# Order of queues and slots around the window attention: convolution halves, last tiles' transposes, one unit's store, first qkv products

### What does this kernel compute?

```python
x = x + 0.5 * ffn(layernorm(x))      # shared part, and 2 of 8 experts for each row
x = x + attention(layernorm(x))
x = x + 0.5 * ffn(layernorm(x))

# ffn: shared = (silu(x @ sw1.T) * (x @ sw2.T)) @ sw3.T, hidden size 2048
#      routed = the two experts of highest sigmoid score, hidden size 256 each
# attention, two branches of 8 channels, windows of 1x8 and of 8x1 tokens:
lepe = conv_depthwise_3x3(v) + cb
attn = softmax(q * scale @ k.T)
out = attn @ v + lepe
att = concatenate([x1, x2]) @ proj_w + proj_b
tok = tok + layernorm(att) * ln_w + ln_b
```

### What does the change do?

Four orders are changed, and no arithmetic. The first of a unit's four qkv pieces goes from position 2 to position 3 of its slot. The second half of a unit's convolution is done in the same slot as the first where the unit's merge lies in the slot behind it (or earlier), and a slot later otherwise, as before. SyncE issues the transposes of tiles 28 to 31 ahead of the stores of the tiles normalised in that slot. Where a unit's store falls into the slot in which the unit after next is loaded (unit 3's, in slot 68), it is issued ahead of that load.

```diff
--- before.py
+++ after.py
@@ -983,7 +983,7 @@
         for h in range(HALVES):
             d, b, end = D_SLOT[h], B_SLOT[h], h == HALVES - 1
             PIECES += [(d - 2, m, "turn", h, m) for m in range(2)]
-            PIECES += [((d - 2, 2), (d - 2, 5), (d - 1, 2), (d - 1, 5))[k] + ("qkv", h, k) for k in range(PAIRS)]
+            PIECES += [((d - 2, 3), (d - 2, 5), (d - 1, 2), (d - 1, 5))[k] + ("qkv", h, k) for k in range(PAIRS)]
             PIECES += [(b, 4 + m, "back", h, m) for m in range(2)]
             PIECES += [(b + 1, 1 + 2 * k, "proj", h, k) for k in range(2)]
             PIECES += [OUT_AT[h][m] + ("out", h, m) for m in range(2)]
@@ -1039,6 +1039,7 @@
                 WORK_SLOT[-1][w] = at
         EXP_SLOT = [[at["max", r, 0] + 1 for r in range(2)] for at in WORK_SLOT]
         CONV_SLOT = EXP_SLOT
+        CONV_END = [[s + (s + 1 < WORK_SLOT[h]["merge", 0, 0]) for s in at] for h, at in enumerate(CONV_SLOT)]
 
         def works_at(h, s):
             return [w for w in WORKS if WORK_SLOT[h][w] == s]
@@ -1371,6 +1372,8 @@
                 def slot(s):
                     for h in range(1, HALVES):
                         if s == LOAD_SLOT[h]:
+                            if h >= 2 and s == OUT_AT[h - 2][1][0]:
+                                Half(h - 2).sp_store(e)
                             Half(h).sp_load(e)
                     for p in preps(s, LOADED):
                         p.sp_load(e)
@@ -1386,10 +1389,14 @@
                     for c in combines(s + 1):
                         if c.m % NT >= WAYS:
                             c.sp_load(e)
+                    last = [p for p in preps(s, LOW) if p.n >= 2 * NT - TI]
+                    for p in last:
+                        p.sp_cross(e)
                     for p in preps(s, NORMED):
                         p.sp_store(e)
                     for p in preps(s, LOW):
-                        p.sp_cross(e)
+                        if p.n < 2 * NT - TI:
+                            p.sp_cross(e)
                     if s == -1:
                         load_raw(e, 1)
                         for n in range(4, 6):
@@ -1421,7 +1428,7 @@
                             Half(h).sp_load(e)
                         if s == B_SLOT[h]:
                             Half(h).sp_reload(e)
-                        if s == OUT_AT[h][1][0]:
+                        if s == OUT_AT[h][1][0] and s not in LOAD_SLOT[h + 2:h + 3]:
                             Half(h).sp_store(e)
                     for f in range(2):
                         if s == GATHER_SLOT[f]:
@@ -1818,9 +1825,10 @@
                         other_constants()
                     for h in range(HALVES):
                         for r in range(2):
-                            for half in range(2):
-                                if s == CONV_SLOT[h][r] + half:
-                                    Half(h).pool_conv(e, o, r, half)
+                            if s == CONV_SLOT[h][r]:
+                                Half(h).pool_conv(e, o, r, 0)
+                            if s == CONV_END[h][r]:
+                                Half(h).pool_conv(e, o, r, 1)
                         if s == NORM_SLOT[h] - 1:
                             Half(h).pool_resid(e)
 
```

### Where does the old version spend its time?

How to read it: one execution, slowest core, us unless ns; L and a number is a source line. 1 busy time by engine, 2 the same in 40 slices (tenths; PEclk the granted TensorE clock), 3 DMA queues, 4 the chain that set the end, 5 groups by cost and what they waited for, 6 DMA issues and landing times.

```text
span 1477.3 us, 21867 instructions
## 1 busy us (share of the span) xinstructions
PE 1411.3 (96%) x7494; PEld 680.5 (46%) x7642; DVE 944.7 (64%) x1295; ACT 553.3 (37%) x1153; POOL 499.0 (34%) x424
## 2 busy tenths in 40 slices
PE   4999999999999999999999999999999999999998
PEld 2444444444444544445454444444444444444443
DVE  5778853333448889888889888979925633333233
ACT  4666323333223433445435454444233213333211
POOL 2321132221245464352625443543412132221353
PEclk9999999999999999999999999999999999999999
DMA  9999658887592566176426552445338268888595
GB/s 307 305 350 313 265 153 209 193 193 175 190 285 95 169 204 197 48 224 157 129 72 185 157 157 72 135 153 134 107 100 245 69 181 211 196 188 189 182 309 180
DMA packets 233724, 272.63 MB, mean 185 GB/s; under 512 B 132242, under 2 KB 156818, under 8 KB 230162
## 3 DMA queue, kind: packets, MB, share of 16 engines
q1 hardware_dynamic: 198594, 166.34, 39.4%
q10 hardware_dynamic: 23664, 67.66, 14.5%
q0 software_dynamic: 11360, 37.23, 9.4%
HBM read 168.39 MB, written 72.88 MB: 163 GB/s over the span
## 4 chain that ended last, share of the span: by engine, by line
PE 61%; DVE 12%; issue 7%; DMA 5%; POOL 2%; ACT 2%; SPq 0%; POOLq 0%; ACTq 0%; DVEq 0%
PE bank L1477 23%; PE bank L1600 13%; PE bank L1491 12%; PE bank L1625 7%; DVE region L1146 3%; DMA rows<-x2p 2%; DMA rows<-sorted_y,slots 2%; PE side L1119 1%; PE side L1613 1%; DVE region L1152 1%; DVE rows L686 1%; POOL rows L665 1%; DVE sgh L1846 1%; DVE rows L689 1%; PE side L1252 1%
## 5 line engine op out<-in xcount | busy, mean ns | idle before, releaser
L1477 PE MATMUL bank<-xT,wb 128*128 128x512 bf16 x2609 | 606.1, 381 | 28.6 <-DMA xT<-region 17.7
L1477 PEld LDWEIGHTS bank<-xT,wb 128*128 128x128 bf16 x2688 | 257.0, 98 | 324.3 <-issue 30.9
L1805 POOL TENSOR_TENSOR hs<-sgh,hs 128x512 bf16<-128x512 f32 x126 | 158.1, 1255 | 638.2 <-ACT hs L1697 637.9
L1491 PE MATMUL bank<-wb,hs 128*128 128x512 bf16 x1509 | 355.9, 381 | 1.7 <-issue 0.2
L1491 PEld LDWEIGHTS bank<-wb,hs 128*128 128x128 bf16 x1536 | 148.8, 98 | 174.4 <-issue 1.4
L1600 PE MATMUL bank<-wr,region 128*128 x889 | 217.2, 379 | 1.2
L1697 ACT ACTIVATE hs<-sgh 128x512 bf16<-128x512 f32 x128 | 80.9, 632 | 360.4 <-DVE sgh L1846 360.4
L1846 DVE TENSOR_TENSOR sgh<-bank,sgh 128x512 f32<-128x512 f32 x128 | 88.0, 687 | 158.0 <-PE bank L1477 157.2
L1146 DVE TENSOR_TENSOR region<-region 128x1024 f32<-128x1024 f32 x128 | 181.7, 1443 | 0.9
L1794 POOL DMA_INDIRECT region<-xnd,idxs x78 | 74.3, 953 | 221.4 <-DMA region<-region 212.9
L1152 DVE TENSOR_REDUCE region<-region 128x256 f32<-128x2048 f32 x64 | 146.3, 2286 | 2.2
(11 more groups left out here) (182 smaller groups left out, 1354.5 us busy)
## 6 DMA issues: line engine op xcount, KB each, us to landing
wb<-wsplit ACTq DMA_DIRECT2D x42, 1024.0 KB, 5.9
wb<-wsplit ACTq DMA_DIRECT2D x42, 512.0 KB, 4.3
sorted_y<-region SPq DMA_DIRECT2D x78, 256.0 KB
wsplit<-wb SPq DMA_DIRECT2D x8, 1536.0 KB, 7.7
wr<-wall SPq DMA_DIRECT2D x6, 1536.0 KB, 9.6
rows<-x SPq DMA_DIRECT2D x32, 256.0 KB, 5.5
region<-xln SPq DMA_DIRECT2D x128, 64.0 KB, 3.3
xnd<-rows SPq DMA_DIRECT2D x30, 256.0 KB, 4.8
```

The source lines that it names most:

```text
L1477: m = e.matmul(ps[:], wb[:, w % 2, wp, at:at + P], xt[:, xp, c, :], start=(i == 0), stop=(i == 3 * NDC - 1))
L1491: m = e.matmul(psD[tt][:], hs[:, s % 2, hp, tt * P:(tt + 1) * P], wb[:, w % 2, wp, at:at + D], start=(first and i == 0), stop=(last and i ...
L1805: e.tensor_tensor(hs[:, s % 2, 1, :], sgh[:, s % 2, :], hs[:, s % 2, 0, :], ALU.subtract).then_inc(S("h_lo").sem, 1)
```

### What were the times without the change?

| | |
|---|---|
| time, median of 3 runs | 1479.25 us (1478.41 to 1483.02) |
| profiled execution | 1479.01 us, span 1477.3 us, granted clock 0.997 |
| TensorE (PE) busy | 1411.3 us, 96% |
| VectorE (DVE) busy | 944.7 us, 64%; from 500 to 1000 us 86.58 to 89.76 of each 100 us |
| ScalarE (ACT) busy | 553.3 us, 37% |
| GpSimd (POOL) busy | 499.0 us, 34% |
| DMA | 185 GB/s on the mean |

### What did the forecast say?

TensorE was taken as the bound, busy 1411.3 of 1477.3 us, so only its waits could be won. The terms -1 - 2.7 + 0.5 gave -3.2 us; with other small waits the forecast was 1475.5 us, range 1471.5 to 1480.

### What happened to the run time?

Run time went down by 0.51%.

The changed kernel takes 1473.26 us (median of 6 runs, 1471.43 to 1476.40) against 1480.82 us (median of 6 runs, 1478.41 to 1483.02): ratio 0.9949, 95% interval 0.9933 to 0.9964. A second comparison gave 1474.01 us against 1480.35 us, ratio 0.9962 (0.9945 to 0.998). It is faster by some 5 to 7.5 us.

What follows compares the result with a forecast made beforehand.

Steps and rivals of the forecast that it cites:

- a loss of 1.6 us: At the qkv products, VectorE's merge at 913.67, only 0.24 us ahead of TensorE's transposes, would take back part of -2.6 us.
- other small waits: Elsewhere in the kernel, some further small waits may move along with the counted ones; no separate size given in the prediction.
- The qkv products: Two TensorE stops for ScalarE's turn copy each shrink by about 1.3 us: -2.6 us at most, counted as -1 us.
- the sum of 3.2 us: Whole kernel: qkv products -1, last tiles -2.7, tiles 30 and 31 +0.5, the rest 0, together -3.2 us.
- The last tiles: Transposes of tiles 28 and 29 start some 5 us earlier, ending TensorE's 2.69 us stop ahead of the logits: -2.7 us.
- hand-back: Tiles 30 and 31 may give back 0.5 us, as their parts come little earlier.
- The two zeros: Convolution whole in one slot, and unit 3's store ahead of unit 5's loads: 0 each, as no listed wait names them.
- The way to the other side: ScalarE's later qkv copy, some 1.3 us, delays TensorE in each of eight units: near 1484 us; slower given 0.06.

### Why was the prediction right, and where its steps missed?

The forecast was 1475.5 us, 3.75 us under the 1479.25 us measured till then, with a range of 1471.5 to 1480 us; the time is 1473.26 us. The cause that it named, stops of TensorE that shrink at two places, is the main cause. It put 0.54 on a change within 0.3% and 0.4 on a larger gain; the gain was 0.5% in the first comparison and 0.4% in the second, so the less likely of the two came. The gain was larger than forecast, by medians 7.6 us and then 6.3 us for 3.75 us. That the stops alone (4.1 us) come near the forecast is partly luck: a loss of 1.6 us that did not come, a stop of 0.43 us that was not counted, a loss of 1.49 us where 0.5 us was allowed, and 0.55 us for "other small waits", which no row priced, offset each other.

**The main cause.** TensorE is busy for 96% of the span, so a stop that goes is gained, as far as no other comes in its place. Two edits take stops away: the first qkv product a position later, and the last tiles' transposes ahead of two stores. With these two alone the kernel was 7.0 +- 0.8 us faster in the mean, as fast as with the whole change. At equal granted clock they gain 4.1 +- 0.5 us (qkv alone 3.0 +- 0.4, transposes alone 1.6 +- 0.5), and in the two profiled executions the stops give 2.6 and 1.8 us, 4.4 us together. The rest, some 2 to 3 us, comes with a higher mean granted clock. Small steps at places that the edits do not touch come to another 1.5 us in the first pair of traces.

**The qkv products: the mechanism right, the size too small.** The prediction had both stops shrink by the 1.3 us of six products and took 1.6 of the 2.6 us off again, since unit 5's merge on VectorE (it begins at 913.67 us and ends at 914.36 us) ended only 0.24 us before TensorE wanted it. Both steps of 1.3 us arrived, in both traces of the changed kernel, and nothing was handed back there. The merge moved along with TensorE. VectorE's last stop ahead of it, before:

```profile
904.85 0.69 DVE L1846 TENSOR_TENSOR sgh<-bank,sgh 128x512 f32<-128x512 f32 x1 [2.02 <-PE bank L1477]
```

That stop, the merge and the transposes after:

```profile
901.81 0.69 DVE L1854 TENSOR_TENSOR sgh<-bank,sgh 128x512 f32<-128x512 f32 x1 [1.71 <-PE bank L1484]
...
910.63 0.69 DVE L1198 TENSOR_TENSOR region<-region 128x512 f32<-128x512 f32 x1
...
911.56 0.60 PE L1236 MATMUL side<-ident,region 128*128 128x128 f32 x4
```

The merge begins 3.04 us earlier than in the kernel before, the transposes do as well, and the distance is the old 0.24 us. VectorE itself had stood still for TensorE's products 2.02 us one slot ahead of the merge (1.71 us after the change), so that all it did behind that wait, the merge too, came earlier with TensorE: a margin between two engines is no fixed date. This missed step of 1.6 us is more than the whole 1.2 us that the sum of 3.2 us lacked of the 4.4 us in the traces; the last tiles took 0.4 us of it back.

**Why only two of eight units stopped.** The prediction took it from the list of waits and did not explain it. ScalarE's turn copies are late where the exp of the unit before stands in the slot ahead (after the change):

```profile
802.98 1.28 ACT L1203 ACT_TABLE_LOAD   x1
804.28 0.63 ACT L1203 ACTIVATE region<-region 128x512 f32<-128x512 f32 x1
804.81 0.58 ACT L1112 ACTIVATE region<-side 128x512 f32<-128x512 f32 x1
805.41 1.28 ACT L1694 ACT_TABLE_LOAD   x1
806.71 0.60 ACT L1694 ACTIVATE sgh<-bank 128x512 f32<-128x512 f32 x1
807.20 0.59 ACT L1112 ACTIVATE region<-side 128x512 f32<-128x512 f32 x1
...
807.85 0.92 PE L1120 MATMUL side<-wqkv,region 64*128 64x192 f32 x8 [1.05 <-ACT region L1112]
```

Two table loads of 1.28 us, for exp and back to silu, and both lie ahead of the second turn copy. The schedule puts an exp into the slot before the turn in units 5 and 6 alone (slots 69 and 78). The Trainium skill (ScalarE: Activation LUTs, What ACT_TABLE_LOAD costs) gives about 1283 ns for a load, and this trace agrees; it adds a drain of some 1380 ns, of which the rows show nothing, since each load starts within 0.02 us of the end of the instruction before it, and each activation within 0.02 us of its load's end. The measurement decides: a switch cost 1.28 us here. The stop that is left, 1.05 us, is shorter than one of these loads.

**The last tiles: right cause, hand-back too small.** The transposes had waited behind stores that waited for VectorE's next two tiles, and the stop of 2.69 us went, with one of 0.43 us that the prediction did not count. It allowed 0.5 us for tiles 30 and 31; they took back 1.49 us. The stops of 2.69 and 0.43 us were gone, so TensorE reached them 3.1 us sooner within the slot. But the chain that prepares them, the high part on ScalarE and the low, rest and third part on VectorE, starts in the same slot and takes its own time: the first of the two third parts ran from 1130.49 to 1131.17 us, and TensorE was there at 1129.8 us. Expected -2.2 us, in the traces -1.8 us.

**The two zeros were zeros.** With the convolution's rule and the store alone the kernel took 1481.24 against 1480.15 us, ratio 1.0007 (0.9991 to 1.0023). The prediction put the convolution at nothing because it ends some 8 us before the merge; the plainer reason is that the rule moves nothing in this schedule, since no unit's merge lies in the slot behind a convolution's first half (the nearest is two slots behind). The store did move ahead of the load, and nothing was gained by it.

**What the sum did not contain: the clock.** In one profiled execution of the kernel before, TensorE's granted clock fell to half about 1 us after a stop of 2.26 us, and that cost 1.7 us; in the first profiled execution of the changed kernel it did not fall behind the same stop, in the second (span 1473.3 for 1469.7 us) it did. So 1.7 of the 7.6 us between the first two profiled executions are no doing of an edit at that place. Over the runs, each kernel with the qkv piece moved had the higher mean clock (+0.0012 to +0.0020, which is 1.7 to 2.9 us). That fits a tie to the stops: in the profiles of the kernels whose last tiles stop for 2.7 us the clock fell there in three of four (not in that of before), and in none of the four where the stop is gone. Against a simple tie speaks that filling three other stops of the kernel before with products left its mean clock as it was (0.9949 against 0.9950) and made it 2.9 us slower at equal clock. Whether this part of the gain belongs to the change, or how much of it, stays open.

The Trainium skill (TensorE: Matmul & The Clock Gate, What's actually happening) says of the chip's watch over TensorE's activity that "it doesn't reset when your kernel starts", and that for this reason the point at which the clock changes at a kernel's first matmuls shifts from run to run. That a fall in the middle of a kernel shifts in the same way is inferred from it; three traces here, with a stop of 2.26 or 2.27 us at the same place and the fall in two of them only, agree.

**The way to the other side did not happen.** It was feared that ScalarE, copying the qkv product later, would delay the high part of the hidden rows, in eight units. No such stop is in the changed kernel's waits: the down products that need that part come a slot later, and their one listed wait for the hidden rows is 0.2 us in both kernels.

### What carries over to other kernels?

A stop of the busiest engine that waits for a copy on an engine with a strict order is best read together with what that engine did in the 5 us before: here two table loads, in two units of eight, and moving the wait behind six products paid their 1.3 us both times. A queue that serves several purposes should be read for issues that are ready and stand behind one that waits: the transposes had been ready 5 us. When a stop is taken away, ask which chain the stop had hidden one slot later, and when comparing two runs within 0.5%, look at the granted clock of both before giving a difference to an edit.

### What did the runs show of the hardware that was not expected?

- The scatter between runs of one kernel (1473.15 to 1486.42 us in 79 runs) goes with the mean granted clock (0.991 to 0.998): 1.6 us for each 0.001.
- Falls to half clock came behind stops of TensorE as short as 2.10, 2.11, 2.26 and 2.27 us, and not behind each of them, in an execution in which TensorE is busy for 96%, and cost up to 1.7 us each.
- Extra products that kept TensorE busy by the profile did not always prevent them: in one trace the clock fell behind twelve products by a zero block of 32 rows, where TensorE had not stood still.
